# Running a recommendation tower's second tile of each pair one step later, and loading its one-hot tables in two parts

## The chip, the cores and the metric

The kernel runs on one core of a Trainium2 chip as one launch. The metric is the device time of that core in microseconds (us). Its five instruction streams run side by side and wait for one another through semaphores: PE (matrix multiplies, written to PSUM), DVE (elementwise work), ACT (copies and activations), POOL (here only gathers, issued as indirect DMAs) and SP (all other DMAs).

## The reference

For 2048 rows: look up one 128-wide float32 vector in each of 26 tables, put the row's own 128-wide vector `r_bottom_output` in front, form the 27 x 27 inner products, keep the 351 above the diagonal, append the bottom vector and run a three-layer perceptron.

```python
e = jnp.stack([tbl_0[ids[:, 0]], ..., tbl_25[ids[:, 25]]], axis=1)
all_emb = jnp.concatenate([bottom[:, None, :], e], axis=1)      # 2048 x 27 x 128
gram = jnp.einsum('bfd,bgd->bfg', all_emb, all_emb)
z = gram[:, _TRIU_I, _TRIU_J]                                   # 2048 x 351
h = jnp.concatenate([z, bottom], axis=1)                        # 2048 x 479
h = jnp.maximum(h @ W_top1 + b_top1, 0.0)                       # 512
h = jnp.maximum(h @ W_top2 + b_top2, 0.0)                       # 256
return h @ W_top3                                               # 2048 x 1
```

## The kernel before, in words

The 2048 rows are 16 tiles of 128, worked in 8 steps of a pair of tiles (slot 0 and slot 1). The nine small tables (five of 1250 rows, four of 1000) stay in SBUF; the other 17 are gathered from HBM, 34 gathers to a step (line 255, POOL), each into a buffer that the step before must have used.

**Prologue.** SP loads each small table into one of two staging buffers (`staged`, line 211), 125 partitions wide; the load into a buffer that is in use waits until ACT has rounded it to `table_hi` (line 510) and DVE has made the remainder `table_lo` (line 584).

**One step on PE.** Entry A of a table (`read_table`, line 290): DVE makes a one-hot matrix (`make_onehot`, line 530, in two buffers), and PE multiplies it with `table_hi` and `table_lo`, 20 or 16 multiplies for a table; that gives the vectors of both tiles at once. Entry T (`transpose_group`, line 300) transposes up to four gathered features of one tile. A and T results go through a ring of three PSUM banks, which ACT copies into `embT` (line 440). `gram` (line 316) makes the inner products of one tile; DVE transposes them (`transpose_gram`, line 540); ACT packs them in two copies (lines 446 and 451); PE transposes the packed pairs (entry P, line 326), ACT copies them out, and the perceptron follows: `h1_products` (lines 337 and 342), ReLU on ACT (line 456), `h2_products` (line 354), and `y_of` on DVE (lines 547 and 550).

The order on every engine is the order of the code. Before, the perceptron's first layer runs once a step for both tiles, 256 columns wide, with tables A0 to A3 of the next step put between its parts; its second layer runs in the next step. Step 0 is unrolled, steps 1 to 6 are a loop, and the last step is a body of its own that has no tables of a next step and runs the perceptron by tile, 128 columns wide. Two waits matter below. The first-layer multiplies start only when `y_of` has added the bias of the perceptron result that still lies in the same PSUM bank (`s_h2`). A gather waits for the transpose of the step before.

Of the kernel before, what the change touches and what calls it, by code (L numbers as in the profile page):

```python
# [3 lines left out]

# [9 lines left out]
P = 128  # L14
# [10 lines left out]
STAGES = 2  # L25
BLOCK_KINDS = sorted(set(OH_BLOCKS))
GATHERED = [f for f in range(N_TABLES) if f not in ONE_HOT]
SLOTS = [-1] + GATHERED + OH
# [3 lines left out]
LAST_GATHERED = 0  # L32
# [8 lines left out]
NT1 = H1 // P  # L41

# [15 lines left out]
assert ENTRIES % BANKS != 1


def group_features(j):

    return [(f - 1, f) for f in range(1 + j * GROUP, min(1 + (j + 1) * GROUP, N_ROWS))]


def is_last(step):
    return isinstance(step, int) and step == STEPS - 1


def bank_of(entry):  # L70
    return BANK[RING.index(entry)]


def filled(step, entry):

    if isinstance(step, int) and step == 0 and entry in AHEAD:
        return AHEAD.index(entry) + 1
    body = step - 1 if entry in AHEAD else step
    ring = LAST_RING if is_last(body) else RING
    return len(AHEAD) + ENTRIES * body + ring.index(entry) + 1  # L80


def freed(body, entry):

    ring = LAST_RING if is_last(body) else RING
    i = ring.index(entry)
    ahead_of_it = [k for k in range(i) if bank_of(ring[k]) == bank_of(entry)]
    if ahead_of_it:
        before = ahead_of_it[-1]
    elif isinstance(body, int) and body == 0:  # L90
        return max([n + 1 for n, e in enumerate(AHEAD) if bank_of(e) == bank_of(entry)], default=0)
    else:
        before = max(k for k in range(ENTRIES) if BANK[k] == bank_of(entry)) - ENTRIES
    return len(AHEAD) + ENTRIES * body + before + 1


def dlrm_tower(nc, bottom, ids, oh_ids, tables, oh_tables, row_ids, w1_pairs, w1_bottom, b1, w2, b2, w3, y):
# [4 lines left out]
    with ctx:  # L102
# [23 lines left out]
        h1_sb = sb("h1_sb", [P, NT1, MB])  # L126
# [4 lines left out]
        oh_ids_sb = sb("oh_ids_sb", [ROWS_PER_BLOCK, len(OH), MB], mybir.dt.int32)  # L131
# [12 lines left out]
        s_bot = sem("bottom_loaded")  # L144
# [3 lines left out]
        s_oh_ids = [sem(f"one_hot_ids_loaded_{m}") for m in range(len(OH))]  # L148
# [24 lines left out]
        def mlp_bank(n, tiles):  # L173

            if tiles == [1]:
                return gram_ps[:, n * QUAD // 2:(n + 1) * QUAD // 2, :].rearrange("p q g -> p (q g)")
            return mlp_ps[n][:, :]

        def columns(tiles):
            return slice(tiles[0] * P, (tiles[-1] + 1) * P)  # L180

        def of_tile_0(step):
            return [e for e in RING_T0 if not (is_last(step) and e in NOT_IN_LAST)]

        def nth(step, m):

            return len(OH) * step + m + 1
# [4 lines left out]
        def _(sp):  # L192
            def load_bottom(step):
                sp.dma_start(botT[:, :, :].rearrange("d s b -> d (s b)"), bottom[:, bass.ds(step * MB, MB)]).then_inc(s_bot, 16)

            def load_oh_ids(step, m):

                sp.dma_start(oh_ids_sb[:, m, :], oh_ids[bass.ds(step, 1), m, :].to_broadcast([ROWS_PER_BLOCK, MB])).then_inc(s_oh_ids[m], 16)

            def reload_oh_ids(step, m):  # L200
                sp.wait_ge(s_oh, nth(step - 1, m))
                load_oh_ids(step, m)
# [3 lines left out]
            for m, n in enumerate(OH_BLOCKS):  # L206
# [4 lines left out]
                sp.dma_start(staged[m % STAGES][:, 0:n, :], oh_tables[m].rearrange("(p n) d -> p n d", n=n)).then_inc(s_tab[m % STAGES], 16)  # L211
                if m == 0:
                    load_bottom(0)
# [7 lines left out]
            def loads_of(step):  # L221
                for m in range(len(AHEAD) + 1, len(OH)):
                    reload_oh_ids(step, m)

            def reload_bottom(step):
                sp.wait_ge(s_m1, step * NT1)
                load_bottom(step)


            for m in range(len(AHEAD) + 1):  # L230
                reload_oh_ids(1, m)
            with sp.Fori(1, STEPS - 1) as step:
                loads_of(step)
                reload_bottom(step)
# [412 lines left out]
```

## Time and profile before

| | |
|---|---|
| median of 3 runs | 422.2 us (419.93 to 424.02) |
| profiled execution | 422.25 us, of which the span is 420.4 us |
| busy | PE 348.7, DVE 227.2, ACT 137.9, POOL 263.3 us |
| mean granted PE clock | 0.943 of full |
| first multiply of A4 (the fifth table) | at 71.53 us |
| DVE's second gram transpose of step 0, and of step 7 | at 101.58 and 408.21 us |

The span runs from the first to the last instruction of the profiled execution; 1.85 us of its time lie outside. Busy time is what an engine spent in instructions. DMA issues and waits don't count as busy, and the time of POOL is that of its gathers' descriptor work. A line in the profile is a line of the kernel's file.

### The profile page before, as it was taken

The numbers are of one execution on the slowest core, as the hardware profiler recorded it, in microseconds if no ns is written. First come the engines' busy times: TensorE is split into PE (matmuls) and PEld (weight loads), VectorE is DVE, ScalarE is ACT, GpSimd is POOL, SyncE is SP. The second block draws the span as 40 slices with busy tenths as digits, with TensorE's granted clock in tenths as the row PEclk, the third lists the DMA queues.
The fourth block names the chain that finished last, engine by engine and source line by source line (L and its number), as shares of the span: only waits on it lengthen the run. The fifth ranks groups of instructions, "written<-read, shape, count | busy, mean of one in ns | idle before, by whom it ended". The sixth has DMA issues, their size and how long they took to land.

```text
span 420.4 us, 13944 instructions
## 1 busy us (share of the span) xinstructions
PE 348.7 (83%) x6145; PEld 323.8 (77%) x6145; DVE 227.2 (54%) x147; ACT 137.9 (33%) x255; POOL 263.3 (63%) x278
## 2 busy tenths in 40 slices
PE   0456401877998799999999999999999999999786
PEld 0456401876997699988998899889988998899675
DVE  3465610654584466756576657665766477547111
ACT  1122213332252234423443334333433343234322
POOL 6777750577367774777777777777777777760000
PEclk9995855889999989999999999999999999999899
DMA  4444476422163223511452145114521352220000
GB/s 111 155 153 156 153 181 163 132 60 57 31 124 94 54 53 78 128 52 50 87 142 55 52 80 147 51 52 78 146 58 50 72 149 57 55 65 0 5 3 1
DMA packets 22184, 35.62 MB, mean 85 GB/s; under 512 B 5269, under 2 KB 16205, under 8 KB 22161
## 3 DMA queue, kind: packets, MB, share of 16 engines
q0 software_dynamic: 8704, 17.84, 19.4%
q1 hardware_dynamic: 13456, 17.44, 13.3%
q8 instruction: 18, 0.29, 0.3%
q14 instruction: 6, 0.04, 0.0%
HBM read 35.26 MB, written 0.01 MB: 84 GB/s over the span
## 4 chain that ended last, share of the span: by engine, by line
PE 75%; DMA 13%; issue 5%; ACT 3%; DVE 3%; SPq 0%; ACTq 0%; DVEq 0%
PE ring L290 33%; DMA staged<-tbl 13%; PE gram_ps L316 13%; PE mlp_ps L342 9%; PE ring L300 8%; PE mlp_ps L354 7%; PE mlp_ps L337 3%; ACT table_hi L510 1%; DVE table_lo L584 1%; DVE gramT L540 1%; PE ring L326 1%; ACT embT L440 1%; PE gram_ps L342 1%; ACT gramT L446 0%; PE gram_ps L354 0%
## 5 line engine op out<-in xcount | busy, mean ns | idle before, releaser
L255 POOL DMA_INDIRECT emb<-tbl,ids_sb x272 | 262.6, 965 | 112.8 <-issue 76.5
L530 DVE TENSOR_TENSOR onehot<-oh_ids_sb,row_ids_ps 125x2560 fp32r<-125x2560 int32 (+1 forms) x72 | 184.9, 2575 | 75.4 <-PE ring L290 70.8
L290 PE MATMUL ring<-onehot,table_hi 125*128 125x256 f32 x656 | 178.6, 308 | 50.7 <-DVE table_lo L584 26.8
L290 PEld LDWEIGHTS ring<-onehot,table_hi 125*128 125x128 f32 x656 | 133.2, 203 | 53.5 <-issue 52.5
L290 PE MATMUL ring<-onehot,table_lo 125*128 125x256 f32 x656 | 170.2, 294 | 0.0
L290 PEld LDWEIGHTS ring<-onehot,table_lo 125*128 125x128 f32 x656 | 133.7, 204 | 0.5
L440 ACT COPY embT<-ring 128x256 f32<-128x256 f32 (+2 forms) x152 | 91.7, 674 | 125.6 <-PE ring L290 87.8
L316 PE MATMUL gram_ps<-embT 128*27 128x27 f32 x4096 | 52.7, 194 | 14.2 <-issue 9.9
L316 PEld LDWEIGHTS gram_ps<-embT 128*27 128x27 f32 x4096 | 43.8, 105 | 23.7 <-issue 21.1
L540 DVE STREAM_TRANSPOSE gramT<-gram_ps 128x864 f32<-128x864 f32 x16 | 17.3, 1083 | 63.9 <-PE gram_ps L316 63.9
L300 PE MATMUL ring<-ident,emb 128*128 128x128 f32 x272 | 42.0, 281 | 2.1 <-issue 2.1
L342 PE MATMUL mlp_ps<-pairsT,w1z_sb 117*128 117x256 f32 (+1 forms) x192 | 43.1, 367 | 0.0
L342 PEld LDWEIGHTS mlp_ps<-pairsT,w1z_sb 117*128 117x128 f32 x192 | 34.2, 190 | 5.3 <-ACT pairsT L440 0.4
L300 PEld LDWEIGHTS ring<-ident,emb 128*128 128x128 f32 x272 | 32.3, 145 | 2.8 <-issue 2.4
L354 PE MATMUL mlp_ps<-w_sb,h_sb 128*128 128x256 f32 x120 | 30.0, 395 | 0.0
L510 ACT CAST table_hi<-staged 125x1280 fp32r<-125x1280 f32 (+1 forms) x9 | 10.5, 1163 | 55.7 <-DMA staged<-tbl 55.7
L456 ACT ACTIVATE h_sb<-mlp_ps,b_sb 128x256 f32<-128x256 f32 (+1 forms) x32 | 14.7, 460 | 40.6 <-PE mlp_ps L342 40.6
L354 PEld LDWEIGHTS mlp_ps<-w_sb,h_sb 128*128 128x128 f32 x120 | 22.6, 198 | 2.7
L584 DVE TENSOR_TENSOR table_lo<-staged,table_hi 125x1280 fp32r<-125x1280 f32 (+1 forms) x9 | 12.4, 1378 | 21.8 <-ACT table_hi L510 21.8
L446 ACT COPY gramT<-gramT 128x169 f32<-128x169 f32 x16 | 5.9, 370 | 49.3 <-DVE gramT L540 49.3
L547 DVE TENSOR_TENSOR h_sb<-mlp_ps,b_sb 128x256 f32<-128x256 f32 x15 | 6.3, 419 | 20.6 <-PE mlp_ps L354 20.6
L337 PE MATMUL mlp_ps<-botT,w1b_sb 128*128 128x256 f32 (+1 forms) x64 | 17.2, 369 | 0.0
(28 smaller groups left out, 75.0 us busy)
## 6 DMA issues: line engine op xcount, KB each, us to landing
oh_ids_sb<-oh_ids SPq DMA_DIRECT2D x72, 125.0 KB
emb<-tbl,ids_sb POOLq DMA_INDIRECT x272, 3.8
staged<-tbl SPq DMA_DIRECT2D x5, 625.0 KB
staged<-tbl SPq DMA_DIRECT2D x4, 500.0 KB
botT<-bottom SPq DMA_DIRECT2D x8, 128.0 KB, 2.5
w1z_sb<-w_pairs SPq DMA_DIRECT2D x1, 702.0 KB
w_sb<-w SPq DMA_DIRECT2D x1, 512.0 KB
w1b_sb<-w_bottom SPq DMA_DIRECT2D x1, 256.0 KB
```

The source lines that it names most:

```text
L255: pool.indirect_dma_start(out=emb[:, slot, row, :], out_offset=None, in_=tables[row], in_offset=bass.IndirectOffsetOnAxis(ap=ids_sb[:, ste ...
L290: last = pe.matmul(out, part[:, OH_AT[m] + b, :], onehot[m % 2][:, b, :], start=(b == 0 and part is table_hi), stop=(b == n - 1 and part i ...
L300: last = pe.transpose(ring[bank_of(entry)][:, i, :], emb[:, slot, row, :], ident[:, :])
L316: last = pe.matmul(gram_ps[s * QUAD:s * QUAD + N_FEAT, q, 0:N_FEAT], e, e, start=True, stop=True)
L337: pe.matmul(mlp_bank(m % 2, tiles)[:, 0:P * len(tiles)], w1b_sb[:, m * P:(m + 1) * P], botT[:, at, :].rearrange("d s b -> d (s b)"), start ...
L342: last = pe.matmul(mlp_bank(n % 2, tiles)[:, 0:P * len(tiles)], w1z_sb[:, k, n * P:(n + 1) * P], pairsT[:, k, at, :].rearrange("p s b -> p ...
L354: last = pe.matmul(bank[:, 0:H2], h1_sb[:, k, columns([tile])], w2_sb[:, k, :], start=(k == 0), stop=(k == NT1 - 1))
L440: nc.scalar.copy(out, src).then_inc(s_free, 1)
L510: nc.scalar.copy(table_hi[:, OH_AT[m]:OH_AT[m] + n, :], staged[m % STAGES][:, 0:n, :]).then_inc(s_hi, 1)
L530: nc.vector.tensor_tensor(out=onehot[m % 2][:, 0:n, :], in0=oh_ids_sb[:, m, :].unsqueeze(1).to_broadcast([ROWS_PER_BLOCK, n, MB]), in1=row ...
L540: nc.vector.transpose(gramT[:, slot, 0:N_FEAT, 0:QUAD], gram_ps[:, :, 0:N_FEAT].rearrange("p q g -> p g q")).then_inc(s_gT, 1)
L584: nc.vector.tensor_tensor(out=table_lo[:, OH_AT[m]:OH_AT[m] + n, :], in0=staged[m % STAGES][:, 0:n, :], in1=table_hi[:, OH_AT[m]:OH_AT[m] ...
```

## The change

Each tile now runs its own perceptron, 128 columns wide: that of slot 0 inside its step, that of slot 1 in the next step after table A1. All nine tables are read in their own step. PE has an unrolled step 0, one loop over steps 1 to 7 and a short end; the other engines' loops are unrolled. `gramT`, `pairs`, `pairsT` and `h1_sb` hold one tile instead of two. There are three staging buffers; each table is loaded as 112 and 13 partitions, and the one-hot ids are spread over 128 partitions instead of 125. In step 0 the table loads and the reads of the tables alternate.

```diff
-STAGES = 2
 BLOCK_KINDS = sorted(set(OH_BLOCKS))
+STAGES = 3
...
+RING = [("A", 0), ("P", 1), ("A", 1), ("A", 2), ("A", 3)]
+RING += [e for j in range(GROUPS) for e in (("T", 0, j), ("A", 4 + j))]
+RING += [("T", 1, 0), ("T", 1, 1), ("T", 1, 2), ("P", 0), ("T", 1, 3), ("T", 1, 4)]
...
-        gramT = sb("gramT", [P, PAIR, N_FEAT + 1, TROW])
-        pairs = sb("pairs", [P, PAIR, KT * KP])
-        pairsT = sb("pairsT", [KP, KT, PAIR, P])
+        gramT = sb("gramT", [P, N_FEAT + 1, TROW])
+        pairs = sb("pairs", [P, KT * KP])
+        pairsT = sb("pairsT", [KP, KT, P])
...
-                sp.dma_start(oh_ids_sb[:, m, :], oh_ids[bass.ds(step, 1), m, :].to_broadcast([ROWS_PER_BLOCK, MB])).then_inc(s_oh_ids[m], 16)
+                sp.dma_start(oh_ids_sb[:, m, :], oh_ids[step:step + 1, m, :].to_broadcast([P, MB])).then_inc(s_oh_ids[m], 16)
...
+            def load_table(m):
+
+                n = OH_BLOCKS[m]
+                rows = oh_tables[m].rearrange("(p n) d -> p n d", n=n)
+                for part in (slice(0, WIDE), slice(WIDE, ROWS_PER_BLOCK)):
+                    sp.dma_start(staged[m % STAGES][part, 0:n, :], rows[part]).then_inc(s_tab[m % STAGES], 16)
...
+                load_table(m)
+                if m == 2:
+                    for slot in range(PAIR):
+                        load_bottom(0, slot)
...
+            def h1_begin(step, slot, before):
+
+                if before:
+                    pe.wait_ge(s_h2, step * PAIR + slot)
+                h1_bottom(step, slot, 0)
+                h1_bottom(step, slot, 1)
+                pe.wait_ge(s_free, filled(step, ("P", slot)))
+                h1_pairs(0)
+                h1_pairs(1)
+
+            def h1_end(step, slot):
+                for n in range(2, NT1):
+                    pe.wait_ge(s_h1, NT1 * (step * PAIR + slot) + n - 1)
+                    h1_bottom(step, slot, n)
+                    h1_pairs(n)
...
+            def step_of(step, first):
+                read_table(step, 0, first)
+                if not first:
+                    transpose_pairs(step - 1, 1)
+                read_table(step, 1, first)
+                if not first:
+                    h1_begin(step - 1, 1, True)
+                    h1_end(step - 1, 1)
+                read_table(step, 2, first)
+                read_table(step, 3, first)
+                for j in range(GROUPS):
+                    transpose_group(step, 0, j)
+                    read_table(step, 4 + j, first)
+                transpose_group(step, 1, 0)
+                transpose_group(step, 1, 1)
                 gram(step, 0, first)
...
-                for j in range(BEFORE_GRAM, BEFORE_MLP_END):
-                    transpose_group(step, 1, j)
-
-
-
-            def step_of(step, first):
-                first_tile(step, first)
-                if not first:
-                    h2_products(step - 1, 1, both)
-                for j in range(BEFORE_MLP_END, GROUPS):
-                    transpose_group(step, 1, j)
-                read_table(step + 1, step, 0)
-                gram(step, 1, first)
-                transpose_pairs(step, 0)
-                read_table(step + 1, step, 1)
-                transpose_pairs(step, 1)
+                transpose_group(step, 1, 2)
                 if first:
                     pe.wait_ge(s_w, 16 * 6)
-                h1_products(step, 0, both, filled(step, ("P", 1)), None if first else step * PAIR)
-                h1_products(step, 1, both)
-                read_table(step + 1, step, 2)
-                h1_products(step, 2, both)
-                h1_products(step, 3, both)
-                read_table(step + 1, step, 3)
-
...
+                else:
+                    h2_products(step - 1, 1)
                 transpose_pairs(step, 0)
+                transpose_group(step, 1, 3)
+                h1_begin(step, 0, not first)
+                transpose_group(step, 1, 4)
+                h1_end(step, 0)
+                gram(step, 1, first)
+                h2_products(step, 0)
 
             pe.wait_ge(s_ident, 1)
             step_of(0, True)
+            with pe.Fori(1, STEPS) as step:
                 step_of(step, False)
+            transpose_pairs(STEPS - 1, 1)
+            h1_begin(STEPS - 1, 1, True)
+            h1_end(STEPS - 1, 1)
+            h2_products(STEPS - 1, 1)
...
+            def table_out(step, m):
+
+                copy_out(step, ("A", m))
+                if step == 0 and m + STAGES < NOH:
+                    round_table(m + STAGES)
...
+            for step in range(STEPS):
+                if step > 0:
+                    for m in range(2, NOH):
+                        make_onehot(step, m)
+                if step + 1 < STEPS:
+                    make_onehot(step + 1, 1)
+                transpose_gram(step, 0)
+                if step + 1 < STEPS:
+                    make_onehot(step + 1, 0)
+                if step > 0:
+                    y_of(step - 1, 1)
+                transpose_gram(step, 1)
+                y_of(step, 0)
+            y_of(STEPS - 1, 1)
```

In the rows of the instruction order, one row is one instruction or a run of like ones: line, operation, out<-in, shape, and the semaphores that it waits for. The first place is DVE between the two gram transposes of a step in the loop (`L540` before, `L492` after, is the gram transpose; `128x256` with `mlp_ps` is the bias add that `s_h2` counts). Before:

```order
L539 ISA
L540 STREAM_TRANSPOSE gramT<-gram_ps 128x27x32 [waits gram_done]
L528 REGISTER_ALU [waits one_hot_ids_loaded_1]
L530 TENSOR_TENSOR onehot<-oh_ids_sb,row_ids_ps 125x2560 [waits ring_filled]
L546 REGISTER_ALU
L547 TENSOR_TENSOR h_sb<-mlp_ps,b_sb 128x256 [waits h2_products]
L550 ISA [waits h2_biased]
L550 SCALAR_TENSOR_TENSOR h_sb,y_cols<-h_sb,w_sb 128x256
L539 REGISTER_ALU
L540 STREAM_TRANSPOSE gramT<-gram_ps 128x27x32 [waits gram_done]
```

After (steps 1 to 6):

```order
L473 TENSOR_TENSOR onehot<-oh_ids_sb,row_ids_ps 125x2560 [waits ring_filled,one_hot_ids_loaded_1]
L492 STREAM_TRANSPOSE gramT<-gram_ps 128x27x32 [waits pairs_packed,gram_done]
L473 TENSOR_TENSOR onehot<-oh_ids_sb,row_ids_ps 125x2560 [waits ring_filled,one_hot_ids_loaded_0]
L497 TENSOR_TENSOR h_sb<-mlp_ps,b_sb 128x256 [waits h2_products]
L499 SCALAR_TENSOR_TENSOR h_sb,y_cols<-h_sb,w_sb 128x256 [waits h2_biased]
L492 STREAM_TRANSPOSE gramT<-gram_ps 128x27x32 [waits pairs_packed,gram_done]
L497 TENSOR_TENSOR h_sb<-mlp_ps,b_sb 128x256 [waits h2_products]
L499 SCALAR_TENSOR_TENSOR h_sb,y_cols<-h_sb,w_sb 128x256 [waits h2_biased]
```

Between the two transposes stand, before and after, a one-hot for the next step and then one `y_of`; now a second `y_of`, that of this step's slot 0, follows the second transpose, and of the next step's one-hots only these two are made early.

The second place is PE after slot 0's gram (`gram_ps`) in the loop. Before:

```order
L316 MATMUL gram_ps<-embT 27x27 x127
L300 MATMUL ring<-ident,emb 128x128 [waits ring_copied_out,gathered_1_2]
L300 MATMUL ring<-ident,emb 128x128 x3
L271 REGISTER_ALU [waits gathered_1_3]
L300 MATMUL ring<-ident,emb 128x128 [waits ring_copied_out]
L300 MATMUL ring<-ident,emb 128x128 x3
L354 MATMUL mlp_ps<-w_sb,h_sb 128x256 x4
L271 REGISTER_ALU [waits gathered_1_4]
L300 MATMUL ring<-ident,emb 128x128 [waits ring_copied_out]
L276 ISA
L271 REGISTER_ALU [waits onehot_ready]
```

After:

```order
L330 REGISTER_ALU
L333 MATMUL mlp_ps<-w_sb,h_sb 128x256 [waits h1_ready]
L333 MATMUL mlp_ps<-w_sb,h_sb 128x256 x2
L332 REGISTER_ALU
L333 MATMUL mlp_ps<-w_sb,h_sb 128x256 [waits h1_ready]
L254 REGISTER_ALU [waits pairs_packed]
L298 MATMUL ring<-ident,pairs 117x128 [waits ring_copied_out]
L298 MATMUL ring<-ident,pairs 117x128 x2
L254 REGISTER_ALU [waits gathered_1_3]
L277 MATMUL ring<-ident,emb 128x128 [waits ring_copied_out]
L277 MATMUL ring<-ident,emb 128x128 x3
L302 MATMUL mlp_ps<-botT,w1b_sb 128x128 [waits h2_biased]
```

Behind slot 0's gram the second-layer multiplies of the tile before stay (`w_sb,h_sb`); the pairs transpose and the first layer of the same tile now follow within a few rows, and the first layer waits for `h2_biased`, where before a gram, two tables and two pairs transposes stood between.

The third place is SP's start. Before:

```order
L198 DMA oh_ids_sb<-oh_ids 125x256
L211 DMA staged<-tbl 125x1280
L194 DMA botT<-bottom 128x256
L198 DMA oh_ids_sb<-oh_ids 125x256
L211 DMA staged<-tbl 125x1280
L198 DMA oh_ids_sb<-oh_ids 125x256
L211 DMA staged<-tbl 125x1280 [waits table_lo_ready,table_hi_ready]
```

After:

```order
L179 DMA oh_ids_sb<-oh_ids 128x256
L191 DMA staged<-tbl 112x1280
L191 DMA staged<-tbl 13x1280
L179 DMA oh_ids_sb<-oh_ids 128x256
L191 DMA staged<-tbl 112x1280
L191 DMA staged<-tbl 13x1280
L179 DMA oh_ids_sb<-oh_ids 128x256
L191 DMA staged<-tbl 112x1280
L191 DMA staged<-tbl 13x1280
L176 DMA botT<-bottom 128x128 x2
L179 DMA oh_ids_sb<-oh_ids 128x256
L191 DMA staged<-tbl 112x1280 [waits table_lo_ready,table_hi_ready]
```

Three tables are issued before the first wait instead of two, each in two DMAs, and the bottom vectors move behind them.

## Rows read from the trace of the kernel before

**Rows 1.** The page: shares of the chain that ended last, by line.

```profile
PE ring L290 33%; DMA staged<-tbl 13%; PE gram_ps L316 13%; PE mlp_ps L342 9%; PE ring L300 8%; PE mlp_ps L354 7%; PE mlp_ps L337 3%; ACT table_hi L510 1%; DVE table_lo L584 1%; DVE gramT L540 1%; PE ring L326 1%; ACT embT L440 1%; PE gram_ps L342 1%; ACT gramT L446 0%; PE gram_ps L354 0%
```

**Rows 2.** The chain, whole span: start us, us, what (x counts instructions).

```profile
1.96 10.65 DMA staged<-tbl
12.64 1.27 ACT table_hi L510
...
56.81 12.41 DMA staged<-tbl
...
71.53 3.75 PE ring L290 x16
...
166.94 1.92 PE ring L290 x16
```

**Rows 3.** DMA queues from 16 to 57 us: packets, MB, share of 16 engines.

```profile
q1 hardware_dynamic: 1579, 4.38, 28.2%
```

**Rows 4.** DMA queues from 57 to 68 us, while the weights load.

```profile
q1 hardware_dynamic: 1290, 2.01, 77.5%
```

**Rows 5.** DVE in the prologue, by time: start us, us, instruction, idle before.

```profile
6.91 2.82 DVE L530 TENSOR_TENSOR onehot<-oh_ids_sb,row_ids_ps 125x2560 fp32r<-125x2560 int32 x1 [3.64 <-DMA oh_ids_sb<-oh_ids]
...
28.82 1.49 DVE L584 TENSOR_TENSOR table_lo<-staged,table_hi 125x1280 fp32r<-125x1280 f32 x1 [2.97 <-ACT table_hi L510]
...
50.13 2.28 DVE L530 TENSOR_TENSOR onehot<-oh_ids_sb,row_ids_ps 125x2048 fp32r<-125x2048 int32 x1
```

**Rows 6.** Windows: us, busy by engine (instructions), PEclk, DMA share, GB/s.

```profile
101.58:191.29 89.71, 84.76 (x1534) 79.09 (x1535) 53.55 (x34) 31.43 (x60) 58.41 (x63) 0.98 0.32 75
191.29:233.77 42.48, 41.47 (x766) 38.55 (x765) 26.80 (x17) 15.60 (x30) 32.08 (x35) 1.00 0.36 83
408.21:420.40 12.19, 8.99 (x60) 7.84 (x60) 2.80 (x7) 3.30 (x9) 0.00 (x0) 1.00 0.01 2
```

**Rows 7.** PE by time, from step 4's slot-0 gram on, and at a pairs transpose.

```profile
236.35 0.59 PE L326 MATMUL ring<-ident,pairs 128*117 128x128 f32 x3 [0.34 <-ACT embT L440]
...
263.11 3.73 PE L316 MATMUL gram_ps<-embT 128*27 128x27 f32 x256
266.77 1.10 PE L300 MATMUL ring<-ident,emb 128*128 128x128 f32 x8
267.70 1.89 PE L354 MATMUL mlp_ps<-w_sb,h_sb 128*128 128x256 f32 x8
269.43 0.27 PE L300 MATMUL ring<-ident,emb 128*128 128x128 f32 x1
```

**Rows 8.** DVE by time, the same stretch of step 4.

```profile
267.51 1.08 DVE L540 STREAM_TRANSPOSE gramT<-gram_ps 128x864 f32<-128x864 f32 x1 [2.36 <-PE gram_ps L316]
268.52 2.78 DVE L530 TENSOR_TENSOR onehot<-oh_ids_sb,row_ids_ps 125x2560 fp32r<-125x2560 int32 x1
271.23 0.41 DVE L547 TENSOR_TENSOR h_sb<-mlp_ps,b_sb 128x256 f32<-128x256 f32 x1
```

**Rows 9.** ACT by time: the two packing copies of a slot 1.

```profile
234.89 0.35 ACT L446 COPY gramT<-gramT 128x169 f32<-128x169 f32 x1 [6.50 <-DVE gramT L540]
235.27 0.50 ACT L451 COPY pairs<-gramT 128x351 f32<-128x351 f32 x1
```

**Rows 10.** The chain: three first-layer multiplies, 256 and 128 columns.

```profile
243.21 1.30 PE mlp_ps L342 x6
...
413.75 0.67 PE gram_ps L342 x6
```

**Rows 11.** The chain in step 0's first gram: a stretch that waits for nothing shown.

```profile
87.54 2.00 issue
```

**Rows 12.** Windows around a fall of the PE clock, columns as in Rows 6.

```profile
143.30:147.60 4.30, 2.50 (x156) 2.06 (x157) 0.17 (x1) 0.00 (x0) 3.18 (x4) 1.00 0.18 50
147.60:150.80 3.20, 3.20 (x18) 3.20 (x17) 3.20 (x2) 1.72 (x4) 2.48 (x3) 0.50 0.24 67
```

**Rows 13.** The page: POOL's gathers, busy and mean ns, idle before.

```profile
L255 POOL DMA_INDIRECT emb<-tbl,ids_sb x272 | 262.6, 965 | 112.8 <-issue 76.5
```

More of the change, by code:

```diff
@@ L31 @@
 GROUPS = -(-len(GATHERED) // GROUP)
-LAST_GATHERED = 0
 FPAD = 28
@@ L70, in bank_of @@
 def bank_of(entry):
-    return BANK[RING.index(entry)]
+    return RING.index(entry) % BANKS
 def filled(step, entry):
[L76 to L94, printed above, removed]
+    if entry == ("P", 1):
+        return ENTRIES * (step + 1) + (0 if isinstance(step, int) and step == STEPS - 1 else 1)
@@ new lines, in filled, with freed @@
+    i = RING.index(entry)
+    if isinstance(step, int) and step == 0 and i == 0:
+        return 1
+    return ENTRIES * step + i
+def freed(step, entry):
+    if entry == ("P", 1):
+        return ENTRIES * (step + 1) + 1 - BANKS
+    at = filled(step, entry)
+    if isinstance(step, int) and step == 0 and entry != ("P", 1):
+        i = RING.index(entry)
+        before = [k for k in range(i % BANKS, i, BANKS) if RING[k] != ("P", 1)]
+        return filled(0, RING[before[-1]]) if before else 0
+    return at - BANKS
@@ L171, in dlrm_tower, with made @@
         s_out = sem("y_stored")
[L173 to L187, printed above, removed]
+        def made(step, m):
+            if step == 0 or m > 1:
+                return NOH * step + m + 1
+            return NOH * step + 2 - m
         block = ctx.enter_context(nc.Block())
@@ new lines, in step_of @@
+                if step == 0:
+                    act.wait_ge(s_w, 16 * 6)
+                h1_relu(step, 0, 0)
+                h1_relu(step, 0, 1)
+                copy_out(step, ("T", 1, 4))
+                h1_relu(step, 0, 2)
+                h1_relu(step, 0, 3)
+            for m in range(STAGES):
+                round_table(m)
+            for step in range(STEPS):
+                step_of(step)
+            pack_pairs(STEPS - 1, 1)
+            copy_out(STEPS - 1, ("P", 1))
+            for n in range(NT1):
+                h1_relu(STEPS - 1, 1, n)
@@ L521, in _, with make_onehot @@
         def _(dve):
[L522 removed]
+            def make_onehot(step, m):
                 n = OH_BLOCKS[m]
                 dve.wait_ge(s_oh_ids[m], 16 * (step + 1))
[L526 to L528 removed]
+                if m >= 2:
+                    dve.wait_ge(s_fill, filled(step, ("A", m - 2)))
+                elif step > 0:
+                    dve.wait_ge(s_fill, filled(step - 1, ("A", max(k for k in range(NOH) if k % 2 == m % 2))))
                 rows = row_ids_ps[0:ROWS_PER_BLOCK, BLOCK_KINDS.index(n), 0:n]
@@ L553, in _ @@
-            both = [0, 1]
-            def step_of(step, first):
-                if not first:
-                    for m in range(len(AHEAD) + 1, len(OH)):
-                        make_onehot(step, m)
-                    y_of(step - 1, 0, both)
-                make_onehot(step + 1, 0)
-                transpose_gram(step, 0)
-                make_onehot(step + 1, 1)
-                if not first:
-                    y_of(step - 1, 1, both)
-                transpose_gram(step, 1)
-                for m in range(2, len(AHEAD) + 1):
-                    make_onehot(step + 1, m)
```

320 lines of the change are left out of this document (112 added, 208 removed).

## The prediction

> **What bounds the kernel now.** I began with the page's shares of the chain that ended last. PE's lines hold most of it, but one share is no engine's: 13% is loading the small tables [rows 1]. The whole chain shows where it lies: the first link is a table load at 1.96 us, the fifth is issued at 56.81 and lands 12.41 us later, each is followed by a cast on ACT, and the fifth table's multiplies start only at 71.53 [rows 2]. So the kernel has two stages with different limits: some 70 us that wait for tables, and then PE. For the second I cut the span at DVE's second gram transpose of each step. A step of the loop takes 42.48 us at full clock, with PE busy for 41.47 [rows 6]; that is packed, and only PE's work or a new wait can change it. The first two loop steps take 89.71 together, 4.75 more than two such steps; from the last step's second transpose to the end it is 12.19 [rows 6]. The sum to beat is 101.58 (to step 0's second gram transpose) + 306.6 (seven steps) + 12.2 = 420.4, and the profiled execution took 1.85 more, 422.25, as good as the median of 422.2.
>
> **Part 1: up to step 0's second gram.** Why are loads slow? From 16 to 57 us a load is always under way, but SP's queue keeps only 28.2% of the 16 DMA engines busy, the work of 4.5 engines; from 57 to 68 us the same queue, loading weights, keeps 77.5% busy [rows 3, 4]. The tables and the ids are 125 partitions wide; most of the weights are 128 wide. So I read that a 125-wide transfer runs on about 5 engines. The row alone could also mean that the queue is short of work, since a load waits for its buffer; then wider spreading would bring little, and the sum would be rival C's. The Trainium skill, "DMA: Bandwidth & Descriptors", section "Why a DMA increments its semaphore by 16 and not by 1", decides for the engines: a DMA gets the largest number up to 16 that divides its slowest dimension, 5 for 125 and 16 for 112 and 128. The trace agrees, as 28.2% lies just under 5 of 16.
>
> With 112 + 13 partitions and 128-wide ids: 4.38 MB passed in 41 us on 4.5 engines, 23.7 GB/s each [rows 3]; 16 engines would give 380 GB/s. The weights' rate is 2.01 MB in 11 us, 183 GB/s [rows 4]. A table with its ids (some 0.77 MB) takes 2.0 to 4.2 us, under the 4.3 us that DVE needs per table: one-hot 2.82 plus remainder 1.49 [rows 5]. So **DVE becomes the pace**. Three buffers give each load over 8 us. The first table lands between 4 (its issue at 1.96 and 2.0) and 12.6 as before [rows 2]; the ids stand ahead of it, and I take 7. Its cast is 1.27 [rows 2], so its remainder is done at 9.9. Eight more pairs follow: 4 x (2.82 + 1.49) and 4 x (2.28 + 1.2; the 1.2 is 8/10 of 1.49) = 31.2 [rows 5], to 41.1, and table A8's multiplies end at 43 if PE is at 2.4 GHz (1.92 for 16). At 1.2 GHz, where 16 took 3.75 [rows 2], PE paces instead: five tables of 4.7, four of 3.75 and 3.9 of transposes from 10 us on end at 52. DVE's pace leaves PE waiting in between, so the clock will be mixed: I take 46, nearer DVE's row, and keep 43 and 52.
>
> From there to the second gram's end PE does, one after the other: 8 transposes 0.93; gram 3.66; the chain from gram to packed pairs, 0.74 to DVE's start, then 1.08, 0.35 and 0.50 with gaps, 2.75 [rows 7 to 9]; a pairs transpose 0.35 and 4 transposes 0.47; the first layer, 16 multiplies by 0.22, 3.6 [rows 10]; 0.12 for one transpose; gram 3.66. Each of step 0's two grams also stood for about 2.0 with no cause shown [rows 11]; the unrolled step stays, so I keep both. Sum 19.5, so **65.5** instead of 101.58. The weights are issued some 25 us earlier than before and land under A7 and A8; without that cover PE would wait at its first layer.
>
> **Part 2: seven loop steps.** All PE work of a step stays: 9 tables, 34 feature transposes, 2 grams. The first layer goes from 16 multiplies of 256 columns (three take 1.30) to 32 of 128 (three take 0.67) [rows 10]: 7.15 for 6.93, +0.2. The wait at the second pairs transpose, 0.34 to 0.5 [rows 7], goes: slot 1's pairs now have the second layer and table A0 (1.73 and, by 1.92 for 16, 2.4 us [rows 2, 7]) to cover 2.75. That leaves 42.3.
>
> **The added wait** is slot 0's. From the start of the row behind its gram (266.77) PE has 4 transposes 0.46, the second layer 1.73 (267.70 to 269.43 [rows 7]), the pairs transpose 0.35 and 4 transposes 0.46: 3.0 us, then the first layer, which now waits for `y_of`. DVE's order there is transpose, one-hot, bias add, as it was: starts at 267.51, 268.52, 271.23, and the add ends at 271.64 [rows 8], 4.87 after 266.77. Before, a gram and two tables lay between, so nobody waited. Now PE stands for **1.9 us a step**, some 0.6 of it already at the pairs transpose (packed at 2.75, PE there at 2.2). Queued behind the waiting multiply is the whole first layer, then ACT's ReLU and gram 1. If DVE starts right behind the gram instead of 0.74 later, it is 1.2; I take 1.9, the loop's own row. Step 7 makes no one-hot for a next step and loses only 0.6. Six times 1.9 and 0.6 are 12.0. The bias add for slot 1's first layer comes right after the second gram transpose, under A0 and A1: nothing; if late by more than 4 us it would cost.
>
> The 4.75 extra of the loop's first rounds stays (bounds 0 and 7; the loop has a first round again). Sum: 7 x 42.3 + 12.0 + 4.75 = **312.9**.
>
> POOL is hidden: 272 gathers of 0.965 with 0.28 between them (76.5 over 272 [rows 13]) are 339 us, from 3 us on, so the last is issued near 342, while PE needs it some 5 us before its last gram ends at 378. Without that cover the end would follow POOL. The ids' reloads, the halved bottom loads and ACT's smaller ReLUs have over 10 us of cover in a step and cost nothing; without it table A0 would wait. SP issues one more DMA per table, under DVE's 4.3; it would have to take that long to matter.
>
> **Part 3: the end.** The same work as before from the second gram on, 12.2 [rows 6], and a first pass through new code: between 0 and 4 by [rows 11], I take 1.5: **13.7**.
>
> Together 65.5 + 312.9 + 13.7 = 392, plus 1.85: **394 us**.
>
> **Rivals.**
> A. *No new wait*: DVE's add ends before PE is there, or PE's queue hides it. For: DVE idles 2.36 before that transpose [rows 8]. Against: its order puts a 2.78 one-hot ahead of the add. 394 - 12 = 382.
> B. *The clock falls at the new wait.* After 4.3 us in which PE was busy for only 2.50, the granted clock stood at 0.50, the lower of its two levels, for 3.2 us [rows 12]; that loses 1.6. Slot 0's stretch now has 1.9 us of standing and little but transposes around it. Against: that stretch lay among the small multiplies of a gram, and slot 0's wait has denser work on both sides. Once a step: 394 + 11 = 405.
> C. *The split brings nothing*: tables still land as before, the last at 69.2 [rows 2]. A8 then ends near 74 instead of 46: 422, no change. Against it are [rows 3, 4]: the queue has idle engines while tables load. The Trainium skill's page "DMA: Bandwidth & Descriptors" speaks for it under "Rules for kernel authors": two transfers to disjoint partitions serialize, so "Don't bother". The trace has no split load that could show it.
> D. *Slower*: B's mechanism, but the clock stays down. Between slot 0's wait and the end of gram 1 lie over 9 us of PE work; at the lower level for 10 us a step, seven steps lose 35: 429. It decides from 9.3 us a step on (7 x 4.65 = 32, to 426.4). Against: the fall in [rows 12] lasted 3.2, and most PE work around it is dense.
>
> **Chances.** Forecast 0.60, A 0.12, B 0.15, C 0.06, D 0.07. 1% is about what a measurement can tell from no change; C counts as within it. So faster 0.87, same 0.06, slower 0.07. The range runs from A with a first stage some 2 us shorter to B with one 2 us longer, 380 to 407; the forecast's own bounds (A8 at 43 to 52, the wait at 1.2 to 1.9, the first rounds' extra) lie inside it but for their sums at either end.
>
> **What would show it.** Right: the hardware queue busy well over 28% while tables load; step 0's second gram transpose at 62 to 70 us; loop steps of 44 to 44.5 us between second transposes; at the first layer's bottom multiply (128 columns) behind slot 0's gram, 1 to 2 us of idle time put down to DVE's bias add. Wrong: steps of 42.3 (A), a PEclk under 0.95 in loop steps (B, D), table loads still 7 us apart (C), or POOL's last gather later than PE's need.

## The result: 398.1 us, against 394 forecast

| | before | after |
|---|---|---|
| median | 421.56 us (419.93 to 424.02, 4 runs) | 398.09 us (396.81 to 403.21, 4 runs) |
| ratio | | 0.9455, 95% interval 0.9386 to 0.9524 |
| profiled execution, its span | 422.25, 420.4 us | 399.18, 397.4 us |

The time is 23.5 us shorter. It lies inside the range, 4 us above the forecast. The run at 403.21 us was in a slower state and is left out of the ratio, which has two more runs after the change (399.42 and 401.51 us) in it. Cut as in the prediction, at DVE's second gram transpose of each step:

| us | before | forecast | after |
|---|---|---|---|
| start to step 0's second gram transpose | 101.58 | 65.5 | 69.43 |
| seven loop steps | 306.6 | 312.9 | 316.2 |
| from there to the end | 12.2 | 13.7 | 11.75 |

All of the gain is in the first line, and the loop got slower, as forecast. The profile after shows why. First the page's shares of the chain, by line, where loading tables was 13% in [rows 1]:

```profile
PE ring L267 37%; PE gram_ps L290 14%; PE mlp_ps L306 11%; DMA staged<-tbl 6%; PE mlp_ps L333 5%; DVE onehot L473 4%; PE ring L277 4%; PE mlp_ps L302 4%; ACT embT L389 2%; DVE table_lo L483 1%; PE ring L298 1%; ACT table_hi L411 1%; DVE h_sb L497 1%; ACT embT L406 0%; DVE gramT L492 0%
```

The DMA queues of after from 16 to 42 us, while tables load (share of 16 engines last; SP's queue is q1, POOL's gathers q0):

```profile
DMA packets 2881, 6.15 MB, mean 236 GB/s; under 512 B 577, under 2 KB 1459, under 8 KB 2880
...
q1 hardware_dynamic: 2340, 5.03, 85.4%
q0 software_dynamic: 540, 1.10, 19.1%
```

SP's queue, 28.2% busy in [rows 3], now keeps 85.4% of the engines busy, and with the gathers there is nothing left (packet times overlap, so the shares add up to over 100%). DVE in the prologue of after by time (start us, us, instruction, idle before):

```profile
6.41 2.82 DVE L473 TENSOR_TENSOR onehot<-oh_ids_sb,row_ids_ps 125x2560 fp32r<-125x2560 int32 x1 [3.27 <-DMA oh_ids_sb<-oh_ids]
10.50 1.49 DVE L483 TENSOR_TENSOR table_lo<-staged,table_hi 125x1280 fp32r<-125x1280 f32 x1 [1.26 <-ACT table_hi L411]
...
43.01 1.22 DVE L483 TENSOR_TENSOR table_lo<-staged,table_hi 125x1024 fp32r<-125x1024 f32 x1
```

The last remainder is done at 44.23, where before the last table landed only at 69.2 [rows 2]. From the first remainder's end, 11.99, a table takes 4.0 us, and PE goes on to the transposes behind table A8 at 46.47.

The windows of after (us, busy time with instructions of PE, its weight loads PEld, DVE, ACT and POOL, then PEclk, DMA share, GB/s): the first two loop steps, a steady one, the last one, the end:

```profile
69.43:120.03 50.60, 44.63 (x797) 41.80 (x798) 26.75 (x17) 17.10 (x35) 38.34 (x41) 0.93 0.34 81
120.03:165.66 45.63, 43.09 (x798) 40.24 (x799) 26.76 (x18) 17.28 (x35) 34.41 (x37) 1.00 0.34 81
210.89:255.81 44.92, 42.68 (x797) 39.88 (x796) 26.77 (x17) 17.23 (x35) 32.34 (x35) 1.00 0.32 79
345.70:385.65 39.95, 39.64 (x795) 38.21 (x794) 21.37 (x15) 17.10 (x35) 9.66 (x11) 1.00 0.07 20
385.65:397.40 11.75, 8.38 (x52) 6.88 (x52) 2.80 (x7) 3.05 (x8) 0.00 (x0) 1.00 0.01 2
```

A steady step is 2.44 us longer than in [rows 6], at the full clock. PE and DVE of after by time behind slot 0's gram, the stretch of [rows 7, 8]:

```profile
287.97 0.66 PE L277 MATMUL ring<-ident,emb 128*128 128x128 f32 x4
288.40 1.08 DVE L492 STREAM_TRANSPOSE gramT<-gram_ps 128x864 f32<-128x864 f32 x1 [4.48 <-PE gram_ps L290]
289.41 2.78 DVE L473 TENSOR_TENSOR onehot<-oh_ids_sb,row_ids_ps 125x2560 fp32r<-125x2560 int32 x1
290.52 0.58 PE L298 MATMUL ring<-ident,pairs 128*117 128x128 f32 x3 [0.16 <-ACT pairs L397]
292.11 0.41 DVE L497 TENSOR_TENSOR h_sb<-mlp_ps,b_sb 128x256 f32<-128x256 f32 x1
292.58 0.71 PE L302 MATMUL mlp_ps<-botT,w1b_sb 128*128 128x128 f32 x4 [1.04 <-DVE h_sb L497]
```

That is the wait the prediction named: one-hot ahead of bias add, first layer behind it.

### The profile page after: what moved, and what is told of

Read it like the earlier page. It is cut to its first block, busy times and chain, and to the rows that moved or that the text cites. A ratio compares the mean times of both kernels' runs of the same rounds, so it can differ in the third digit from the quotient of the medians.

```text
span 397.4 us, 14107 instructions
## 1 busy us (share of the span) xinstructions
PE 350.0 (88%) x6369; PEld 326.7 (82%) x6369; DVE 227.1 (57%) x147; ACT 149.0 (38%) x291; POOL 265.2 (67%) x278
## 4 chain that ended last, share of the span: by engine, by line
PE 76%; DVE 7%; issue 6%; DMA 6%; ACT 4%; SPq 1%; DVEq 0%
PE ring L267 37%; PE gram_ps L290 14%; PE mlp_ps L306 11%; DMA staged<-tbl 6%; PE mlp_ps L333 5%; DVE onehot L473 4%; PE ring L277 4%; PE mlp_ps L302 4%; ACT embT L389 2%; DVE table_lo L483 1%; PE ring L298 1%; ACT table_hi L411 1%; DVE h_sb L497 1%; ACT embT L406 0%; DVE gramT L492 0%
## 5 line engine op out<-in xcount | busy, mean ns | idle before, releaser
L267 PE MATMUL ring<-onehot,table_hi 125*128 125x256 f32 x656 | 168.9, 296 | 21.6 <-DVE table_lo L483 16.2
L267 PE MATMUL ring<-onehot,table_lo 125*128 125x256 f32 x656 | 162.5, 286 | 0.0
L267 PEld LDWEIGHTS ring<-onehot,table_hi 125*128 125x128 f32 x656 | 127.5, 194 | 26.5 <-issue 26.3
L267 PEld LDWEIGHTS ring<-onehot,table_lo 125*128 125x128 f32 x656 | 127.8, 195 | 0.2
L492 DVE STREAM_TRANSPOSE gramT<-gram_ps 128x864 f32<-128x864 f32 x16 | 17.3, 1083 | 104.1 <-PE gram_ps L290 104.1
L306 PE MATMUL mlp_ps<-pairsT,w1z_sb 117*128 117x128 f32 x384 | 51.7, 278 | 0.1
L306 PEld LDWEIGHTS mlp_ps<-pairsT,w1z_sb 117*128 117x128 f32 x384 | 47.6, 195 | 0.3 <-ACT pairsT L389 0.3
L402 ACT ACTIVATE h_sb<-mlp_ps,b_sb 128x128 f32<-128x128 f32 x64 | 23.5, 368 | 36.2 <-PE mlp_ps L306 36.2
L333 PE MATMUL mlp_ps<-w_sb,h_sb 128*128 128x256 f32 x128 | 32.0, 394 | 0.0
L302 PE MATMUL mlp_ps<-botT,w1b_sb 128*128 128x128 f32 x128 | 23.6, 287 | 5.2 <-DVE h_sb L497 5.2
L302 PEld LDWEIGHTS mlp_ps<-botT,w1b_sb 128*128 128x128 f32 x128 | 18.5, 195 | 6.6 <-DVE h_sb L497 6.6
L483 DVE TENSOR_TENSOR table_lo<-staged,table_hi 125x1280 fp32r<-125x1280 f32 (+1 forms) x9 | 12.3, 1369 | 1.9 <-ACT table_hi L411 1.8
```

The source lines that it names most:

```text
L267: last = pe.matmul(out, part[:, OH_AT[m] + b, :], onehot[m % 2][:, b, :], start=(b == 0 and part is table_hi), stop=(b == n - 1 and part i ...
L302: pe.matmul(mlp_ps[n % 2][:, 0:P], w1b_sb[:, n * P:(n + 1) * P], botT[:, slot, :], start=True, stop=False)
L306: last = pe.matmul(mlp_ps[n % 2][:, 0:P], w1z_sb[:, k, n * P:(n + 1) * P], pairsT[:, k, :], start=False, stop=(k == KT - 1))
L333: last = pe.matmul(mlp_ps[0][:, 0:H2], h1_sb[:, k, :], w2_sb[:, k, :], start=(k == 0), stop=(k == NT1 - 1))
L402: nc.scalar.activation(h1_sb[:, n, :], mlp_ps[n % 2][:, 0:P], ACT.Relu, bias=b1_sb[:, n:n + 1]).then_inc(s_h1, 1)
L483: nc.vector.tensor_tensor(out=table_lo[:, OH_AT[m]:OH_AT[m] + n, :], in0=staged[m % STAGES][:, 0:n, :], in1=table_hi[:, OH_AT[m]:OH_AT[m] ...
```

## The experiments

Each expectation stands as it was written before the run. The windows of all runs, cut at second gram transposes (us; "steady" is one step from 3 to 6):

| kernel | to step 0's | step 1 | step 2 | steady | step 7 | span |
|---|---|---|---|---|---|---|
| before | 101.58 | 45.84 | 43.87 | 42.36 to 42.80 | 46.60 | 420.4 |
| after | 69.43 | 50.60 | 45.63 | 44.92 to 45.23 | 39.95 | 397.4 |
| add first | 67.52 | 47.01 | 45.56 | 43.71 to 43.79 | 39.97 | 386.8 |
| unsplit | 99.91 | 49.13 | 45.32 | 44.92 to 44.96 | 39.98 | 425.8 |
| before, wide | 72.49 | 47.06 | 44.29 | 42.38 to 42.67 | 44.94 | 392.6 |
| two buffers | 69.50 | 53.65 | 45.32 | 44.92 to 44.95 | 39.97 | 399.9 |
| gathers once | 72.49 | 51.92 | 43.33 | 41.86 to 41.89 | 40.59 | 387.5 |
| plain traffic | 71.36 | 52.18 | 43.33 | 41.86 to 41.89 | 40.60 | 386.8 |
| no remainder | 69.39 | 51.10 | 46.79 | 44.95 to 45.00 | 39.97 | 398.9 |

Between kernels that run the same work there, the prologue varies by 1.9 us (67.52 and 69.43; 72.49 where only later gathers are left out) and step 1 by 4.5 (49.13 to 53.65; the granted clock there was 0.93 in after and 0.88 with two buffers), so what follows rests on the steady steps wherever it can.

**1. Are the loads the gain? The old order with the new loads.** To the kernel before:

```diff
-                sp.dma_start(staged[m % STAGES][:, 0:n, :], oh_tables[m].rearrange("(p n) d -> p n d", n=n)).then_inc(s_tab[m % STAGES], 16)
+                rows = oh_tables[m].rearrange("(p n) d -> p n d", n=n)
+                for part in (slice(0, 112), slice(112, ROWS_PER_BLOCK)):
+                    sp.dma_start(staged[m % STAGES][part, 0:n, :], rows[part]).then_inc(s_tab[m % STAGES], 16)
...
-                sp.dma_start(oh_ids_sb[:, m, :], oh_ids[bass.ds(step, 1), m, :].to_broadcast([ROWS_PER_BLOCK, MB])).then_inc(s_oh_ids[m], 16)
+                sp.dma_start(oh_ids_sb[:, m, :], oh_ids[bass.ds(step, 1), m, :].to_broadcast([P, MB])).then_inc(s_oh_ids[m], 16)
```

> The kernel before with only the loads changed: tables in 112 + 13 partitions, ids 128 wide, still two buffers, the old order and the old perceptron. Loads theory: all of the gain lies in the loads; the wait for tables that ended at 71.5 us ends near 45, and the time is 394 to 400, no worse than the changed kernel, whose steps are longer. Rival: running each tile's perceptron by itself and reading all tables in their own step carries a good part of the gain: 408 or more.

Measured 394.29 us (392.6 to 394.8), ratio 0.9315 (0.9277 to 0.9354). The loads alone bring more than the whole change. Its windows, step 1, a steady step, step 7 and the end:

```profile
72.49:119.56 47.07, 42.52 (x765) 39.80 (x766) 26.73 (x18) 15.89 (x30) 35.80 (x38) 0.96 0.31 83
206.52:248.98 42.46, 41.47 (x766) 38.57 (x765) 26.78 (x18) 15.61 (x30) 32.09 (x35) 1.00 0.32 84
333.82:378.76 44.94, 40.92 (x771) 38.16 (x770) 21.29 (x15) 17.08 (x34) 11.91 (x13) 1.00 0.10 25
378.76:392.60 13.84, 10.65 (x60) 9.25 (x60) 2.80 (x7) 3.29 (x9) 0.00 (x0) 0.87 0.01 2
```

Against this kernel the order by tile gains 3.1 us before step 0's second transpose and 7.1 in the last step and the end (58.8 to 51.7), and loses 14.9 in steps 1 to 6 (261.3 to 276.3). That leaves 4.8 lost. The 3.1 us are what is left of a larger gain. In this kernel, as in the one before, PE reads the tables from A5 on only behind ACT's last cast, because the casts stand ahead of the copies that free PE's banks:

```profile
43.18 0.55 PE L292 MATMUL ring<-onehot,table_hi 125*128 125x256 f32 x1 [9.56 <-ACT embT L442]
```

A8's multiplies end at 56.1 here and at 46.6 in after, where reads and loads alternate; after then runs slot 0's first layer ahead of the second gram.

**2. The new order with the old loads.** To the kernel after:

```diff
-                for part in (slice(0, WIDE), slice(WIDE, ROWS_PER_BLOCK)):
-                    sp.dma_start(staged[m % STAGES][part, 0:n, :], rows[part]).then_inc(s_tab[m % STAGES], 16)
+                sp.dma_start(staged[m % STAGES][:, 0:n, :], rows).then_inc(s_tab[m % STAGES], 16)
```

and the ids again 125 wide.

> The changed kernel with each table loaded in one DMA of 125 partitions and the one-hot ids again 125 wide; three buffers and the new order stay. Engine theory: a 125-wide transfer runs on five DMA engines, so tables land some 7 us apart again, step 0's second gram transpose comes at 92 to 98 us instead of 69, and the time is about 422. Rival: the gain came from the third buffer and from alternating loads with table reads, and the width does nothing: under 402, with the transpose at 69 to 73.

Measured 427.81 us (424.71 to 429.35), ratio 1.0108 (1.0048 to 1.0168): 1% slower than before, with step 0's second transpose at 99.91, a little later than expected. SP's queue from 16 to 57 us of this kernel is back where it was in [rows 3]:

```profile
q1 hardware_dynamic: 1668, 4.37, 29.3%
```

The same bytes in the same time on the same share of engines, with three buffers instead of two: what the load lacked was engines, not buffers or work in its queue. Rival C had leaned on the Trainium skill, "DMA: Bandwidth & Descriptors", section "Rules for kernel authors", by which two transfers to disjoint partition halves aren't worth it; here the split, with the wider ids, is worth 28 to 30 us (experiments 1 and 2), because 125 rows do not spread as 112 do. How much of it is the tables' and how much the ids' was not tried; a table has 500 or 625 KB, its ids 125.

**3. Is the third buffer worth anything?** `STAGES = 2` in the kernel after.

> The changed kernel with two staging buffers instead of three. DVE theory: one-hot plus remainder, 4.3 us a table, sets step 0's pace, and a load with its cast and remainder fits into two of those: within 2 us, 396 to 400. Rival: loads take some 10 us from issue to landing beside the others, so two buffers make the pace 5 us or more a table: 5 to 8 us longer, 403 to 406.

Measured 401.23 us (399.57 to 402.66), ratio 0.9484 (0.9439 to 0.9529), 3 us above after and between the two expectations. The windows decide: step 0's second transpose comes at 69.50 against 69.43. The whole difference is in step 1 (53.65), where no table is staged, at a clock of 0.88. The third buffer brings nothing that these runs can show.

**4. Who sets step 0's pace, DVE or the DMA engines?** To the kernel after (and the same wait less before PE's read):

```diff
                     sp.wait_ge(s_hi, m - STAGES + 1)
-                    sp.wait_ge(s_lo, m - STAGES + 1)
...
-                    for part in (table_hi, table_lo):
+                    for half, part in enumerate((table_hi, table_hi)):
...
                 make_onehot(0, m)
-                split_lo(m)
```

> The changed kernel, but DVE makes no remainder of the tables in step 0 (it leaves out the nine subtractions), TensorE multiplies the rounded table twice instead, so that its work is the same, and a staging buffer is free when ACT has cast it. In step 0 of the changed kernel DVE is almost never idle and gets a table done in 4.1 to 4.7 us, and at the same time the DMA engines are busy 99% of the stretch. If DVE sets the pace, nine subtractions of 1.2 to 2.4 us leave the path: step 0's second gram transpose comes at 57 to 60 us instead of 69.4 and the time is 385 to 389 us. If the DMA engines set it (235 GB/s), the tables still arrive every 4 us or so, and step 0 gains 3 us or less: 395 to 399 us.

Measured 401.68 us (2 runs), ratio 0.9463 (0.9281 to 0.9646), above both expectations; step 0's second transpose at 69.39. With 12.3 us less DVE work the tables came no earlier. ACT's last three casts in this kernel, by time, each waiting for its table:

```profile
35.10 1.05 ACT L409 CAST table_hi<-staged 125x1024 fp32r<-125x1024 f32 x1 [2.06 <-DMA staged<-tbl]
38.74 1.05 ACT L409 CAST table_hi<-staged 125x1024 fp32r<-125x1024 f32 x1 [1.49 <-DMA staged<-tbl]
42.48 1.05 ACT L409 CAST table_hi<-staged 125x1024 fp32r<-125x1024 f32 x1 [1.59 <-DMA staged<-tbl]
```

and the waits of the same kernel from 5 to 46 us (us in total, times, longest):

```profile
ACT table_hi L409 <- DMA staged<-tbl: 26.4, 9, 7.2
...
DVE onehot L471 <- PE ring L265: 10.0, 4, 3.8
```

Here the loads set the pace: the smaller tables arrive 3.7 us apart, with DVE standing for 10 us. In the kernel after they came 3.1 us apart, and the last load was issued right behind the remainder that freed its buffer (DVE, SP and ACT of after):

```profile
32.28 1.22 DVE L483 TENSOR_TENSOR table_lo<-staged,table_hi 125x1024 fp32r<-125x1024 f32 x1
33.57 0.76 SPq L191 DMA_DIRECT2D staged<-tbl  x2
36.48 1.05 ACT L411 CAST table_hi<-staged 125x1024 fp32r<-125x1024 f32 x1 [0.89 <-DMA staged<-tbl]
39.54 1.05 ACT L411 CAST table_hi<-staged 125x1024 fp32r<-125x1024 f32 x1 [0.88 <-DMA staged<-tbl]
```

Without the remainders that load is issued at 32.52, and its cast starts 10 us later instead of 6. The engines are full in both kernels, at 241 and 238 GB/s from 5 to 46 us. So the run shows that a faster DVE would gain nothing; it does not show that DVE is idle in after. There the first remainder ends at 11.99, eight more pairs at the prediction's 31.2 would end at 43.2, and the last ends at 44.23: DVE and the loads are nearly level. Four kernels run the same work up to there. At 240 (add first), 236 (after), 219 (plain traffic) and 213 GB/s (gathers once) from 16 to 42 us, their last casts start at 38.96, 39.54, 42.72 and 43.80. Why the rate differs between them was not tried.

**5. The added wait: the bias add ahead of the one-hot.** To the kernel after:

```diff
                 transpose_gram(step, 0)
-                if step + 1 < STEPS:
-                    make_onehot(step + 1, 0)
                 if step > 0:
                     y_of(step - 1, 1)
+                if step + 1 < STEPS:
+                    make_onehot(step + 1, 0)
                 transpose_gram(step, 1)
```

> The changed kernel with two lines exchanged on DVE: the bias add of the tile before comes ahead of the one-hot for the next step. Wait theory: in steps 1 to 6 PE stands 1.0 to 1.6 us before slot 0's first layer because of that one-hot; those stands go, the loop steps fall from 44.9 to about 43.7, and the time by some 7 us, to 391. Rival: the wait only moves (the first layer then waits for the pairs, or table A0 for its one-hot): within 2 us of the changed kernel, 396 to 400.

Measured 391.14 us (388.62 to 397.18), ratio 0.9251 (0.9198 to 0.9305): the fastest of all, ahead of both kernels. PE and DVE behind slot 0's gram, in this kernel:

```profile
236.48 1.08 DVE L492 STREAM_TRANSPOSE gramT<-gram_ps 128x864 f32<-128x864 f32 x1 [4.51 <-PE gram_ps L290]
238.47 0.42 DVE L497 TENSOR_TENSOR h_sb<-mlp_ps,b_sb 128x256 f32<-128x256 f32 x1 [0.90 <-PE mlp_ps L333]
239.28 2.81 DVE L473 TENSOR_TENSOR onehot<-oh_ids_sb,row_ids_ps 125x2560 fp32r<-125x2560 int32 x1
239.45 0.61 PE L302 MATMUL mlp_ps<-botT,w1b_sb 128*128 128x128 f32 x4
```

The first layer starts with no idle time, and the steady step falls from 44.92 to 43.77: the wait cost 1.15 us a step, and the one-hot, 1.8 us later behind the transpose, costs nobody. Steps 2 to 6 give 5.1 of the 10.6 us between the spans. Another 5.5 lie in step 0, where the swap changes nothing (1.9), and in step 1 (3.6, of which the swap itself may account for some 1.2); I count the rest as variation between runs, though it wasn't shown.

**6. Why is a gram 3.5 us in the loop and 2.15 in the last step?** (Counted from its first multiply's start to its last one's.) The rows of after in a steady step's gram, PE, its weight loads and POOL:

```profile
284.26 3.78 PE L290 MATMUL gram_ps<-embT 128*27 128x27 f32 x256
285.07 0.94 POOL L244 DMA_INDIRECT emb<-tbl,ids_sb  x1 [0.30 <-issue]
285.71 0.59 PEld L290 LDWEIGHTS gram_ps<-embT 128*27 128x27 f32 x56 [0.17 <-issue]
286.32 0.94 POOL L244 DMA_INDIRECT emb<-tbl,ids_sb  x1 [0.30 <-issue]
286.46 0.31 PEld L290 LDWEIGHTS gram_ps<-embT 128*27 128x27 f32 x22 [0.17 <-issue]
286.96 0.58 PEld L290 LDWEIGHTS gram_ps<-embT 128*27 128x27 f32 x56 [0.19 <-issue]
287.57 0.94 POOL L244 DMA_INDIRECT emb<-tbl,ids_sb  x1 [0.30 <-issue]
287.72 0.21 PEld L290 LDWEIGHTS gram_ps<-embT 128*27 128x27 f32 x10 [0.18 <-issue]
```

and of the last step's, when POOL has nothing left to gather:

```profile
374.10 2.33 PE L290 MATMUL gram_ps<-embT 128*27 128x27 f32 x256
```

PE pauses about twice per gather, and the pauses repeat every 1.25 us as the gathers do. Two kernels tested it. The first gathers in step 0 alone:

```diff
-            for step in range(STEPS):
+            for step in range(1):
...
-                pe.wait_ge(s_emb[slot][j], 16 * len(rows) * (step + 1))
+                pe.wait_ge(s_emb[slot][j], 16 * len(rows))
```

> The changed kernel, but only step 0 gathers the embedding rows; the later steps compute on the same rows again (so they leave 238 of the 272 gathers out). Question: each gram of a loop step takes 3.4 to 3.6 us with four or five pauses of about 0.27 us in it, and only 2.15 us in the last step, when the gathers are over. If the gathers make the pauses, the grams of all loop steps fall to about 2.2 us, a loop step takes about 42.3 us instead of 44.9 and the time is about 380 us (376 to 384). If something else differs in the last step (its place at the end, no next one-hot), the grams stay at 3.5 us and the time at 396 to 400.

The second adds to it plain loads from SP, behind each reload of ids:

```diff
+                    sp.dma_start(extra[:, i, :], oh_tables[i][0:P, :]).then_inc(s_extra[i], 16)
```

> As the kernel with gathers in step 0 alone, but SP issues 28 plain loads of 64 KB per loop step (steps 1 to 6) from a table into a tile that nobody reads, 4 behind each reload of the one-hot ids: nearly as many bytes as the gathers left out (34 of 64 KB), without GpSimd and without its descriptors. If the traffic into SBUF makes the gram's pauses, the grams are back at about 3.5 us and the time is within 3 us of the changed kernel's (394 to 400). If it is the gathers' own work (descriptors made by GpSimd), the grams stay at about 2.2 us and the time is within 3 us of the kernel with gathers in step 0 alone (about 380).

Measured 387.23 us for the first and 386.51 for the second (2 runs each), ratios 0.9123 (0.8919 to 0.9328) and 0.9106 (0.8903 to 0.9309). The steady step is 41.87 in both, as expected (42.3). A steady window of the first, and a gram in it:

```profile
209.64:251.49 41.85, 40.51 (x797) 38.77 (x798) 26.75 (x17) 17.13 (x35) 0.00 (x0) 1.00 0.14 31
```

```profile
238.67 2.33 PE L288 MATMUL gram_ps<-embT 128*27 128x27 f32 x256
```

The same of the second, and SP's queue during that gram (237.8 to 240.2 us):

```profile
208.77:250.65 41.88, 40.55 (x797) 38.80 (x798) 26.75 (x17) 17.15 (x35) 0.00 (x0) 1.00 0.28 75
```

```profile
237.83 2.33 PE L304 MATMUL gram_ps<-embT 128*27 128x27 f32 x256
```

```profile
q1 hardware_dynamic: 472, 0.28, 55.4%
```

So the gathers cost PE 3.05 us a step, 2.75 of it in the two grams. Plain loads, in packets of under 2 KB each and with 55.4% of the engines busy at that moment, cost nothing: it is not the amount of traffic. (They fall on slot 0's grams only; slot 1's had none of them.) Whether it is POOL's descriptor work or the descriptors' own path stays open. The times are 3 us above the range that was expected: up to step 1's second transpose these two runs took 124 us, against 120 in after. Of the difference, 3.1 and 1.9 us lie in step 0, where the last table came some 4 and 3 us later (the rates in experiment 4); the rest is not explained. The gathers were in the kernel before too, so they are no part of the difference.

## Why the prediction was right, and where it was off

One slip ahead: the table whose multiplies start at 71.53 us in the kernel before is the sixth, A5 (16 multiplies), not the fifth; A4's began at 44.62. The sum did not use it. And where the text speaks of 16 and 32 first-layer multiplies a step, the trace has 32 and 64, half as long each; the products, 6.93 and 7.15, are the same.

**Loads: right, with a wrong rate and a partly lucky number.** More engines was the cause (experiments 1 and 2). The Trainium skill, "DMA: Bandwidth & Descriptors", section "Why a DMA increments its semaphore by 16 and not by 1", gives 5 engines to 125 partitions and 16 to 112: 29.3% against 85.4% busy agree. The step that failed is the rate: 16 engines at 23.7 GB/s each, 380 in all, assumed that engines do not slow one another. They moved 236 with the gathers, 14.8 each. [Rows 4] held that figure: 183 GB/s on 77.5% of 16 engines is 14.8 each. So the loads have no slack, and "DVE becomes the pace" is half of it: DVE and the loads are nearly level (experiment 4). That A8 ended within 1 us of the 46 taken is partly luck. The 46 stood between 43 and 52 for a mixed clock, but from table A4 on the granted clock was 0.99; what came on top of 43 is the first table, cast at 9.14 where 7 was taken, and some 1.0 us for which DVE stood.

**From A8 to the second gram: 23.0 instead of 19.5.** The clock was mixed there (0.78 from 46 to 69.4), which the sum had left out: the first layer up to gram 1 took 5.0 instead of 3.7, and the rows before it 0.8 more. The grams, to the start of the row behind each, took 7.06 and 5.46 instead of 5.66. Their long pauses, "no cause shown" in the prediction, have a likely one in the trace after. PE's first gram by time:

```profile
47.43 2.59 PE L290 MATMUL gram_ps<-embT 128*27 128x27 f32 x150
53.01 1.55 PE L290 MATMUL gram_ps<-embT 128*27 128x27 f32 x106 [2.98 <-issue]
```

One of the two queues that load instructions, from 46 to 136 us (packets, MB, share):

```profile
q8 instruction: 11, 0.18, 0.8%
```

One 16 KB packet of these 11 starts at 50.4, in the 2.98 us pause. From 46 us to the end of step 1 PE stands six times for 1.3 to 3.0 us, and each time such a packet starts within 1.2 us of the pause's begin; from 121 us until the loop is over there is none on this queue. So code comes in while step 0 and the loop's first round run, and then hardly any more. The Trainium skill, "Runtime: NRT & Kernel Launch", section "Instruction fetch mechanics", has the 16 KiB blocks, and calls their cost mostly hidden; here PE stood for 1.3 us and more at six of eleven. That the loads cause the pauses is read from their times and was not tried.

**Loop: wait right in place, too large; the base too small.** The wait is 1.15 us in a steady step (experiment 5), just under the lower of the two values in the prediction: DVE starts 0.43 after PE's transposes, not 0.74 as before. The base is 43.77 instead of 42.3. By the sums of PE's start-to-start times in a steady step, the first layer costs 0.77 more than before (forecast 0.2) and the feature transposes 0.9 more beside the wait (forecast 0), while the pairs transpose gave back 0.1 (forecast 0.4); the second layer costs 0.4 more and the table reads 0.8 less, both forecast at 0. What makes these differences was not tried. In six steps that is +8.8 for the base and -4.5 for the wait; that the two partly cancel is luck. Steps of 44.9 lie just outside the 44 to 44.5 that the prediction named as its sign.

**First rounds, last step, end.** Steps 1 to 3 take 6.7 more than three steady ones, forecast 4.75. Step 7 took 39.95, forecast 42.9: 2.7 of the 4.97 that it saves against a steady step is its two grams, 2.14 us each once the gathers are over, which the prediction did not see though the kernel before shows it; without a next one-hot the wait went altogether. The end took 11.75, forecast 13.7: the new code there cost nothing visible, and step 7, now a round of the loop, needs none. In the kernel before, whose last step is a body of its own, six instruction loads start between 376 and 409 us, and PE's two longest pauses there, 2.14 and 1.96 us, begin within 0.6 us of one.

Together: +3.9, +3.3, -1.95, which is the 5.3 us between 392.1 and 397.4.

**The rivals.** A (no wait) falls with the 1.04 us row; made true by hand in experiment 5 it gives 391. B and D (the clock falls at the wait) fall with PEclk 1.00 in steady steps. C falls with experiments 1 and 2.

## What to carry to other kernels

Look at the share of DMA engines that a transfer keeps busy before anything else: a partition count with few divisors, split into a wide part and a rest, was worth more than the whole new order around it. When an order by tile brings a producer and its consumer close together, go through each other engine for work that stands between them by habit; moving one add ahead of one one-hot gave 1.15 us a step. Test a pace by removing the engine's work, and compute from the rows what that engine alone would allow: here two limits were level, so taking one away gained nothing and the right number hid the second.

## What the runs showed of the hardware

- With the table loads spread over 16 engines beside the gathers, the engines are full at 213 to 240 GB/s (16 to 42 us, four kernels); on 4.5 engines each had moved 23.7 GB/s, now 13.3 to 15.
- A stream of 256 short multiplies takes 2.14 us alone and 3.4 to 3.6 us while indirect gathers are issued; 115 GB/s of plain loads did not slow it (experiment 6).
- POOL issues a gather every 1.25 us, so the 34 of a step take 42.4 us; the shortest steady steps with gathers (42.4 to 42.7 us, experiment 1) already run at that pace, and no forecast of a step with its gathers should lie below it.
